# Products of zeros in TensorE's waits, and a rounding moved behind the first norm, in the front of a vision tower

### Which function is being tuned?

```python
h = _L0_tok_ref(x, L0_tok_W)                       # patches, rfft, embedding
h = concatenate([cls_tok, h], axis=1)              # (8, 1025, 64)
h = h + _L0_attn_ref(_layernorm(h), W_Q, W_K, W_V) # retention with rotation and decay
h = h + _L0_ffn_ref(_layernorm(h), gate_w, gate_b, w1, b1, w2, b2, gamma, beta)
h = h + _L1_attn_ref(_layernorm(h), W_qkv, b_qkv, ...)   # 16 heads of 4, linear attention
h = h + _L1_ffn_ref(_layernorm(h), Wq_pk, pk_keys, Wq, keys_table, values_table, Wo)

# the experts: 16 of them, 2 used by each token, all computed
gate_logits = x @ gate_w + gate_b
topk_vals, topk_idx = top_k(gate_logits, 2); topk_w = softmax(topk_vals)
h = relu(einsum('bsh,ehf->bsef', x, w1) + b1)
expert_out = einsum('bsef,efh->bseh', h, w2) + b2
y = x + sum(topk_w * take(expert_out, topk_idx))   # then a norm with gamma, beta
# the last block: product keys, 8 heads, 16 of 4096 rows each, then causal attention
```

### Which lines change?

Two things. A tile of zeros (128 x 512, float16) is set by VectorE as its first instruction, and TensorE multiplies it with itself, n times in a row, at six places of the front: 22 times ahead of the first norm's turn, 20 ahead of the second's, 12 ahead of the turn of the gates, 14 behind the experts, 6 ahead of the last third of the sums over heads, and 16 ahead of the last norm's turn. The result goes to a PSUM bank that nothing reads at that time. And in ScalarE's list the rounding of the raw weights stands behind the first norm's root and copies.

```diff
+        still = sb("still", [128, 512], F16)
+        AFTER_TOKENS, AFTER_RETENTION, BEFORE_GATES, AFTER_EXPERTS, BEFORE_LAST_HEADS, AFTER_PROJ = 22, 20, 12, 14, 6, 16
+        s_still = sem("zeros_set")
@@ tensor
+            def fill(n):
+                for _ in range(n):
+                    pe.matmul(psC[:, 1, :], still[:, 0:128], still[:, :], start=True, stop=True)
...
+            pe.wait_ge(s_still, 1)
             pe.wait_ge(s_hin, 1)
+            fill(AFTER_TOKENS)
             turn_normed(NORM1)
...
             pe.wait_ge(s_c2, 16 * len(later))
+            fill(AFTER_RETENTION)
             turn_normed(NORM2, x2)
...
                 if n == TURN_GATES_AT:
+                    fill(BEFORE_GATES)
                     pe.wait_ge(s_gates, 1)
...
             turn_y(NU - 1)
+            fill(AFTER_EXPERTS)
...
             for i in range(NI):
+                if i == NI - 3:
+                    fill(BEFORE_LAST_HEADS)
...
+            fill(AFTER_PROJ)
             turn_normed(NORM4, x2)
@@ scalar
             act.copy(hT[:, 1:513], psB[0:D, 0, :]).then_inc(s_hT_a, 1)
+            root(1)
+            copy_normed(NORM1, xT)
             act.wait_ge(s_split_in, 32 * len(to_split))
             for _, raw, hi, _ in to_split:
                 act.copy(hi[:, :, :], raw).then_inc(s_hi, 1)
-            root(1)
-            copy_normed(NORM1, xT)
             act.wait_ge(s_v_ps, 1)
@@ vector
+            v.memset(still[:, :], 0.0).then_inc(s_still, 1)
             for bank in range(len(fold_banks)):
```

### Where does the old version spend its time?

The page is one execution under the profiler, slowest core; times in us unless marked ns, Lnnn a source line. Parts: engine busy times, 40 slices in busy tenths (PEclk is TensorE's granted clock), DMA queues, the critical chain, the costliest instruction groups (busy, mean ns, idle before and its releaser), DMA issues. The chain is left out here.

```text
span 1058.5 us, 14879 instructions; the slowest of 8 cores (1017.0 to 1058.5 us)
## 1 busy us (share of the span) xinstructions
PE 913.2 (86%) x4508; PEld 611.0 (58%) x4508; DVE 728.5 (69%) x2676; ACT 501.8 (47%) x1245; POOL 361.8 (34%) x388
## 2 busy tenths in 40 slices
PE   7478999976677589999999989988999968888897
PEld 3365333334444366566666656665766647777776
DVE  0643113355798699989989889888665437887786
ACT  1214122123554345555455545454555446777775
POOL 7300000010003355666656566555566310112110
PEclk9555555565999799999999999999999989999999
DMA  9400000000020013111311311131111000000000
GB/s 226 132 1 0 0 1 0 1 0 0 1 80 24 25 38 121 40 44 41 122 38 43 120 43 41 39 118 38 41 43 41 25 13 1 2 1 1 2 1 11
DMA packets 14771, 41.22 MB, mean 39 GB/s; under 512 B 7196, under 2 KB 7342, under 8 KB 13796
## 3 DMA queue, kind: packets, MB, share of 16 engines
q0 software_dynamic: 11168, 22.35, 7.5%
q1 hardware_dynamic: 3524, 17.93, 5.2%
HBM read 39.99 MB, written 0.26 MB: 38 GB/s over the span
## 5 line engine op out<-in xcount | busy, mean ns | idle before, releaser
L1133 PE MATMUL memory_psKV<-memory_sb_ww,kept_sb_table 128*128 128x342 f32 x1088 | 415.0, 472 | 0.0
L1013 POOL DMA_INDIRECT memory_sb_fetched<-in_rows_dram,memory_sb_f_index x301 | 298.8, 993 | 297.1 <-PE memory_psKV L1107 120.2
L1472 DVE SCALAR_TENSOR_TENSOR memory_sb_ww<-memory_psS,memory_sb_ww 128x684 f32<-128x684 f32 x272 | 233.5, 860 | 60.7 <-ACT memory_sb_ww L1244 56.0
L1244 ACT ACTIVATE memory_sb_ww<-memory_psS 128x684 f32<-128x684 f32 x272 | 200.9, 751 | 142.7 <-PE memory_psS L1067 112.8
L1133 PEld LDWEIGHTS memory_psKV<-memory_sb_ww,kept_sb_table 128*128 128x128 f32 x1088 | 178.6, 192 | 20.0 <-issue 0.9
L1067 PE MATMUL memory_psS<-memory_sb_stack,kept_sb_sel 128*128 128x342 f16 x544 | 124.6, 311 | 26.4 <-DVE memory_sb_ww L1472 19.6
L1107 PEld LDWEIGHTS memory_psKV<-memory_sb_f_w,memory_sb_fetched 128*128 128x128 f32 x602 | 105.1, 190 | 47.8 <-issue 0.5
L1067 PEld LDWEIGHTS memory_psS<-memory_sb_stack,kept_sb_sel 128*128 128x128 f16 x544 | 47.3, 99 | 93.1 <-DVE memory_sb_ww L1472 39.8
L716 DVE TENSOR_TENSOR front_sb_hid<-front_sb_hid,front_psB 128x342 f32<-128x342 f32 x48 | 24.5, 511 | 98.6 <-PE front_psB L429 77.3
L1107 PE MATMUL memory_psKV<-memory_sb_f_w,memory_sb_fetched 128*128 128x8 f32 x602 | 82.1, 223 | 0.0
L1767 DVE TENSOR_TENSOR attn_sb_ex_lo<-attn_psB,attn_sb_ex_hi 114x342 fp32r<-114x342 f32 x144 | 63.3, 452 | 26.7 <-ACT attn_sb_ex_hi L1746 24.4
(11 more groups left out here) (303 smaller groups left out, 1452.9 us busy)
## 6 DMA issues: line engine op xcount, KB each, us to landing
kept_sb_table<-in_table_dram SPq DMA_DIRECT2D x6, 2048.0 KB
memory_sb_fetched<-in_rows_dram,memory_sb_f_index POOLq DMA_INDIRECT x301
front_sb_xt<-in_x_dram SPq DMA_DIRECT2D x4, 544.0 KB, 11.1
kept_sb_table<-in_w_dram SPq DMA_DIRECT2D x2, 512.0 KB, 17.6
front_sb_wsp<-in_L_tok_W_dram SPq DMA_DIRECT2D x1, 630.0 KB
kept_sb_table<-in_wq_dram SPq DMA_DIRECT2D x2, 256.0 KB, 20.4
front_sb_w<-in_w_dram POOLq DMA_DIRECT2D x1, 512.0 KB, 15.0
kept_sb_pkeys<-in_pkeys_dram POOLq DMA_DIRECT2D x1, 512.0 KB, 19.6
```

Of the source, the lines that this page charges most:

```text
L1013: v.indirect_dma_start(fetched[:, n % RING, :], None, t["rows"], bass.IndirectOffsetOnAxis(f_index[:, g % 2, b:b + 1], 0)).then_inc(s_fetc ...
L1133: mm = pe.matmul(psKV[:, 0:C3], tab[:, h % 2, kt, :], ww[:, m % WW, k, :], start=False, stop=(kt == KT - 1))
L1244: act.activation(ww[:, m % WW, :, :], bank(m), ACT.Exp).then_inc(s_exp, 1)
L1472: v.scalar_tensor_tensor(ww[:, m % WW, :, :], bank(m), -SHIFT, ww[:, m % WW, :, :], ALU.is_ge, ALU.mult).then_inc(s_weight, 1)
```

### How fast was the old version?

| what | value |
|---|---|
| time, median of 3 | 1068.87 us (1066.05 to 1069.14) |
| profiled execution | 1060.26 us; its slowest core's span 1058.5 us |
| spans of the cores | 1046.1, 1058.2, 1036.8, 1058.5; 1018.5, 1025.0, 1021.3, 1017.0 us |
| mean granted TensorE clock | 0.878 to 0.887 |
| TensorE busy | 913.2 us (86%) |
| VectorE, ScalarE, GpSimd busy | 728.5, 501.8, 361.8 us |

### What was predicted before the run?

Up to about 258 us, TensorE waits for VectorE and ScalarE in the norms and is itself the limit in the experts, at 1.2 GHz. Gains of 7 + 58 + 8 - 5 = 68 us give 1001 us, range 984 to 1050 us.

### Did it help?

The kernel now needs 6.6% less time.

The changed kernel takes 999.44 us (median of 4, 995.50 to 1000.63) against 1068.39 us before: a ratio of 0.9345, 95% interval 0.9297 to 0.9393. Its profiled execution took 995.50 us. The forecast was 1001 us.

A forecast was written before the change was run, and what follows sets the result against it.

The forecast's parts named there:

- The main cause: In the experts: TensorE at 2.4 GHz instead of 1.2 shortens the stage from 132 to 74 us, 58 us gained.
- That the clock would be held: In the experts: a stage entered at 2.4 GHz keeps it, as the less dense memory stage does; 58 us rest on it.
- the strongest way to a slower kernel: At the gates: clock falls again, experts stay at 1.2 GHz, fills outlast waits by some 15 us: 1077 us; slower 0.05.
- The order of the rounding: At the first norm: moved rounding frees about 4 us for the root, 5 for the tiles, less 2: 7 us gained.
- The term for the rotation: Beside the rotation: GpSimd's subtraction now runs there, which gives perhaps 2 us back.
- The rest of the sum: Outside the experts: some 8 us gained at the higher clock, about 5 us lost to overlong fills and VectorE stalls.
- the step that failed: Projections and retention: the higher clock shortens them, part of some 8 us shared with heads and the memory stage's start.

### Why was the prediction right, and which steps were off?

**The main cause.** The experts run at 2.4 GHz instead of 1.2. Before, they took 132.5 us on core 1 at a granted clock of 0.50 with TensorE busy all the time; now they take 75.1 us at 1.00. That is 57.4 of the 64.5 us by which the span of core 1 got shorter (the kernel's time fell by 69 us). With all the zeros but the old order of the rounding the kernel took 1007.5 us, with the new order and no zeros 1057.5. The forecast had 58 us, from the ratio of one pair of products at both levels (0.79 to 1.40 us). It held because nothing else limits the stage at the higher clock: ScalarE is busy for 24 of 75 us and VectorE for 33.

**That the clock would be held was right, and is shown.** The argument was that the memory part holds 2.4 GHz with TensorE busy for 1.33 of 2 us. The direct proof is a kernel with the old order and no fill in any wait, but 18 products of zeros (5.4 us) in the middle of the experts: granted clock 0.50 ahead of them, 1.00 behind them to the stage's end, 35 us faster. So the experts keep whichever level they have: over 132 us their own products did not raise the clock, and over 75 us they did not lose it.

**Which of the zeros do it.** The twelve ahead of the turn of the gates. Without them and with the other 78 the kernel takes 1060.3 us and the experts stay at 0.50; with them alone (and the new order) it takes 1003.4 us. They stand in a wait of 3 us, behind ten units of w1 products that raise the clock by themselves and ahead of the experts' steady part. In the kernel before, these units had raised the clock too (1.00 from 86 to 88 us on its slowest core), and it was back at 0.50 from 88 us on, behind the same wait: the twelve products keep a clock that was already there. This was the danger that the forecast named as the strongest way to a slower kernel, that the clock falls at the gates; taking the fill out shows it happen. The Trainium skill (TensorE: Matmul & The Clock Gate, What's actually happening) says that the default state is throttled and that activity releases the throttle. The traces agree in that added products raised the clock; but the experts before, busy for 132 of 132 us, stayed at 1.2 GHz, and there the measurement decides.

**The order of the rounding: total right, one term off.** The forecast was 7 us (9 gained at the norm, 2 given back beside the rotation). With the new order alone the ratio to the kernel before is 0.9946 (0.9902 to 0.9990), 6 us, and the memory part starts 6.3 us earlier. The term for the rotation was too small, above all in the whole change: the two additions of VectorE, 1.5 us before, took 4.1 us with the order alone (2.6 us given back) and 5.5 us with the zeros as well (4.0 us). In both, the first addition ends 0.6 us behind the end of GpSimd's subtraction (42.39 and 41.77 us in the whole change). With the zeros the projections ahead of it run at the higher clock, it starts earlier in that subtraction and waits longer. The Trainium skill (SBUF — State Buffer, Who interferes with whom) says that a VectorE instruction with two SBUF inputs contends with a GpSimd instruction that reads SBUF, and one with at most one SBUF input, outside the two-port modes, does not; the traces agree: the rotation's multiplications, with one input in PSUM, kept their 0.55 us beside the same subtraction.

**The rest of the sum: near in total, made up otherwise.** The forecast had 8 us gained from projections, retention, heads and the start of the memory part at the higher clock, less 5 us for fills that outlast their waits and stalls of VectorE: 3 us. Measured are 1.4 us at the memory part's start (190.9 us with the new order and the twelve products at the gates, 189.5 with all 90). The parts:

- From the first norm to the retention's sum nothing is gained: from the variances to that sum, 26.1 to 26.3 us on four cores and 29.2 to 30.7 on four with the twelve products only, 26.5 to 31.0 with all. The higher clock shortens the projections, but on core 1 the first fill holds the first turn back by 1.2 us, and the rotation gives back another 1.4 us beside GpSimd. This is the step that failed: the forecast let the higher clock shorten this stretch.
- From there to the first spread of the gates 3 us are gained (22.5 to 19.3 us).
- Behind the experts the higher clock is worth 3.5 us where a core has it (33.9 against 37.4 us), but only three of eight cores do, and the fill of 14 products costs every core 3 us, as it delays projections that the last norm waits for.

**The luck in the number.** That the forecast came within 2 us of the time is in part luck: on core 1 the memory part alone took 617 to 634 us from one profile to the next. The start of the memory part is the better test, 66.0 us earlier against a forecast of 68.

What stays open: where the scatter of the memory part on the first die comes from. No kernel with the best of all counts was tried, nor one with useful products in the wait for the gates in place of zeros. And why a core comes to the higher clock behind the experts or does not was not settled.

### What carries over to other kernels?

Read the granted clock of each long stage beside its busy time: a stage with TensorE busy all the time may run at half speed from end to end, and what it costs is the stage's length times one minus the ratio of one product at both levels (here 0.56). Then look at the clock just ahead of the stage: here it was already up, and a wait of 3 us lost it. If a stage can hold the higher clock but not reach it, a few us of dense dummy products can be enough (here 2.8 us in the last wait ahead of it, or 5.4 us in its middle); fills elsewhere have to earn their place one by one, and the one that stood ahead of work on the chain cost about its full length (3.0 of 3.2 us). Moving work off a collision moves the collision: look at who will stand beside it in the new place.

### What did the runs show of the hardware that was not expected?

- The same mix of products kept either level of the clock: it ran at 0.50 for 132 us and at 1.00 for 75 us, and 5.4 us of extra products of zeros moved it from the one to the other for the rest of the stage.
- Products of zeros raise the clock (from 0.50 to 1.00 across that burst), as products of data do (the ten first units of the experts). All eight cores ran the experts at a granted clock of 1.00 at the same time. The Trainium skill (TensorE: Matmul & The Clock Gate, Seeing it yourself) tells of a limiter that takes a die to 13/16 of the clock when a third core runs dense products; no window of the experts here shows that level.
- Cores with the same list differ in the stretch behind the experts by 3.5 us (33.9 or 37.4 us). On cores 0 and 1 the fill of six products starts at the same time, 169.4 us, and takes the same 2.74 us; behind it the clock rises on core 1 and not on core 0. The same window on core 1 and on core 0:

```profile
170.00:180.00 10.00, 9.69 (x51) 4.91 (x49) 6.83 (x31) 2.88 (x6) 0.00 (x0) 0.90 0.00 0
...
170.00:180.00 10.00, 9.69 (x34) 5.47 (x32) 4.30 (x12) 0.66 (x2) 0.00 (x0) 0.50 0.00 0
```
